# A convolution and state-space block on 8 cores: the last 33 frequencies turned through DRAM instead of by TensorE, and the setup's DMAs in another order

## The chip, the cores and the metric

The kernel runs on the 8 cores of one Trainium2 chip, one batch row per core, with no exchange between them. The time is that of the slowest core, in microseconds of the device (us). TensorE (PE) multiplies, VectorE (DVE), ScalarE (ACT) and GpSimd (POOL) work on elements, and SyncE (SP) issues most DMAs. Matrices lie in SBUF, products in PSUM, and what goes in or out in DRAM. ACT issues DMAs too, in a queue of its own.

## What is computed

For each batch row, x has 64 channels (C), 161 frequencies (F) and 400 time steps (T). Cut to what matters here:

```
u = x as (B*T, C, F)
y = causal convolution of u along C with a kernel K per frequency     # S4D
y = gelu(y + u * Dskip)
y = Wout @ y + bout                     # 161 -> 322, over the frequencies
y = y[:161] * sigmoid(y[161:])
x = y + x
g = sigmoid(Wg @ layernorm(x) + bg)     # over channels
x = Wi @ x + bi
y = conv(layernorm(x * g), Wc)          # 3 taps over the frequencies
```

The two layernorms are over channels and frequencies together, for each time step. The time steps do not depend on each other.

## The kernel before

The time axis is cut into 4 chunks of 100 steps (TK). The S4D convolution runs as products of x with a Toeplitz matrix, one per pair of frequencies (81 pairs, in 21 groups of 4, the last of one pair). Its kernel K is built in the setup: the lags are summed on PE, copied by ACT into `kpad` in six parts, stored by SP in `kdram`, and read back in Toeplitz form by `toeplitz(part)` into `toep` in seven parts of two DMAs each. In chunk 0 all 21 groups follow the setup; their x comes in the ring `xring` (groups 0 to 6) and in two large loads `x_first[1]` (7 to 13) and `x_first[2]` (14 to 20).

Every chunk then has three stages.

Mixing (function `mixing` on ACT; loops of 16 groups i of LG = 4 channels on each engine). Wout contracts over the 161 frequencies, which must stand on partitions, while the results of gelu, `z`, have time on partitions. So PE turns `z` in two pieces: the first 128 frequencies (L806), and the last 33 (L815). All products that need full precision are split in a high and a low part, so the 33 frequencies make three sets of rows: high, low, high again, with two rows of ones for the bias, together 101 rows (KR) in `zr`. ACT writes the two high parts (`last_parts`, L625 and L626), POOL subtracts for the low one (`low`, L503), PE turns them, ACT copies them from PSUM into `zrT` (L639). For the first 128, ACT copies the high part (L636) and DVE subtracts for the low one (L1230). Each group has two sub-steps s of two channels with 8 products each (L829, L830, L831, L834), to which ACT's sigmoid (L616), DVE's product (L1242), POOL's add to `x1` (L515) and DVE's statistics (L1222) belong. The banks of PSUM, `sig` and `glu` alternate between two sub-steps.

Gating (function `gating`; 21 groups g). PE turns `x1` (L853), multiplies with the gate weights in parts (L868 to L870) and adds the layernorm's factors (L879, L881); ACT evacuates (L657), applies the sigmoid (L665) and writes the next high gate weights (L607), POOL the low ones (L494); DVE makes the low part (L1260), the product (L1300) and statistics (L1293).

Last phase. v is normed (L700 on ACT, L1315 on DVE), turned (L919), scaled (L1327), split (L696, L541), convolved (L944), evacuated (L1212) and stored.

The S4D groups of the next chunk are put in between as fillers (`s4d`, L787; `gelu`, L598): two at the end of mixing, two and two in the first layernorm, four at the second one, the others in the last phase. Each engine runs in the order that is written. SP's order for a chunk is: four loads of x for the first round of the ring, three for the second, then steps 0 to 23, each with a store of the output (`store`, three steps behind) and the tokens of the next chunk for one group (`load_tokens`), and at steps 1, 10 and 11 further x loads. A DMA whose wait isn't met holds back all behind it on SP.

## Time and profile before

| | |
|---|---|
| Time, median of 3 runs | 681.87 us (681.08 to 683.37) |
| The profiled execution | 680.42 us, span of its slowest core 678.6 us |
| Spans of the 8 cores | 673.9 to 678.6 us |
| Busy of the span: PE, PE weight load, DVE, ACT, POOL | 91%, 87%, 68%, 66%, 60% |
| Mean granted TensorE clock per core | 0.982 to 0.987 of 2.4 GHz |
| DMA | 54.93 MB in 40252 packets, 81 GB/s on average |
| Chain that ended last, by engine | PE 74%, DVE 8%, POOL 6%, DMA 5%, issue 3%, ACT 3% |

All rows are of one execution on the slowest core. The chain that ended last is followed back from the last instruction, at each step to what released it. A timeline gives start and length, and in brackets how long the engine was idle before and what ended that. Matmuls are pipelined: one lasts longer than the distance to the next, so the distance between starts is what one costs.

### The profile page before, as it was taken

The page shows a single profiled execution, that of the slowest core. Times are in us where ns is not written, and L with a number is a line of the kernel's source. Part 1 is how long each engine was busy: PE and PEld are TensorE (multiplying, and loading weights), DVE is VectorE, ACT ScalarE, POOL GpSimd, SP SyncE. Part 2 cuts the span into 40 slices and gives each one's busy share as a digit, 9 for nine tenths or more (in the row PEclk, how much of TensorE's full clock was granted, in tenths as well). Part 3 has the DMA queues.
Part 4 walks back from the last instruction along what each step waited for, and adds up shares of the span by engine and source line. Part 5 has one row for each costly group of instructions (what it writes and reads, how often), then busy time and mean ns, then how long its engine had stood idle before and what let it go on. Part 6 is the DMA issues. An engine that isn't in the chain of part 4 may idle for free.

```text
span 678.6 us, 13868 instructions; the slowest of 8 cores (673.9 to 678.6 us)
## 1 busy us (share of the span) xinstructions
PE 619.7 (91%) x4848; PEld 592.5 (87%) x4848; DVE 459.9 (68%) x1008; ACT 451.2 (66%) x977; POOL 409.1 (60%) x469
## 2 busy tenths in 40 slices
PE   1819898999989999999899999999899999899898
PEld 1319898899889999999889999899889999899887
DVE  7830475768775577678775577678775577678775
ACT  8505776678767676678766766588766676388553
POOL 1230499746466599656375599566375599466364
PEclk9957999999999999999999999999999999999999
DMA  7948700110077510100077600100086300000023
GB/s 182 246 91 142 173 1 2 33 41 2 1 218 221 167 59 1 50 26 1 1 238 218 205 5 1 50 25 2 1 256 215 108 1 1 1 1 2 1 109 137
DMA packets 40252, 54.93 MB, mean 81 GB/s; under 512 B 17766, under 2 KB 29760, under 8 KB 39728
## 3 DMA queue, kind: packets, MB, share of 16 engines
q1 hardware_dynamic: 40064, 51.16, 26.4%
q10 hardware_dynamic: 120, 2.89, 1.9%
q8 instruction: 39, 0.64, 0.4%
q14 instruction: 29, 0.24, 0.1%
HBM read 37.11 MB, written 16.93 MB: 80 GB/s over the span
## 4 chain that ended last, share of the span: by engine, by line
PE 74%; DVE 8%; POOL 6%; DMA 5%; issue 3%; ACT 3%; SPq 1%; DVEq 0%; POOLq 0%; ACTq 0%
PE ps L944 13%; PE ps L787 8%; PE ps L868 6%; PE ps L869 5%; PE ps L870 5%; PE ps L829 5%; PE ps L834 4%; POOL x L515 4%; PE ps L830 4%; PE ps L831 4%; PE ps L853 4%; PE ps L919 4%; DMA kdram<-z 3%; PE ps L815 3%; PE ps L806 3%
## 5 line engine op out<-in xcount | busy, mean ns | idle before, releaser
L515 POOL TENSOR_TENSOR x<-x,turn 100x322 f32<-100x322 f32 x128 | 159.2, 1266 | 19.2 <-DVE turn L1242 18.6
L494 POOL TENSOR_TENSOR gates<-G,gates 64x256 fp32r<-64x256 f32 x168 | 119.6, 712 | 82.9 <-ACT gates L607 75.9
L541 POOL TENSOR_TENSOR parts<-turn,parts 128x400 fp32r<-128x400 f32 (+1 forms) x84 | 85.8, 1025 | 63.2 <-ACT parts L696 62.1
L1242 DVE TENSOR_TENSOR turn<-ps,turn 100x322 f32<-100x322 f32 x128 | 63.2, 494 | 62.1 <-ACT turn L616 61.8
L616 ACT ACTIVATE turn<-ps 100x322 f32<-100x322 f32 x128 | 56.4, 441 | 66.8 <-PE ps L834 66.2
L868 PE MATMUL ps<-gates,parts 128*100 128x256 f32 x324 | 95.2, 294 | 1.5 <-DVE x L1300 1.0
L869 PE MATMUL ps<-gates,parts 128*100 128x256 f32 x324 | 91.0, 281 | 0.0
L870 PE MATMUL ps<-gates,parts 128*100 128x256 f32 x324 | 90.5, 279 | 0.0
L787 PE MATMUL ps<-toep,xring 128*100 128x128 f32 x542 | 71.1, 284 | 20.8 <-DMA toep<-kdram 17.4
L829 PE MATMUL ps<-Wh,parts 128*100 128x322 f32 x256 | 83.7, 327 | 1.3 <-DVE turn L1242 0.8
L787 PEld LDWEIGHTS ps<-toep,xring 128*100 128x100 f32 x542 | 64.9, 175 | 22.5 <-issue 19.8
L1327 DVE TENSOR_TENSOR turn<-ps,w1c 128x400 f32<-128x400 f32 (+1 forms) x84 | 46.9, 558 | 50.7 <-PE ps L919 46.1
L834 PE MATMUL ps<-Wr,parts 101*100 101x322 f32 x256 | 79.9, 312 | 0.0
L830 PE MATMUL ps<-Wl,parts 128*100 128x322 f32 x256 | 79.7, 311 | 0.0
L696 ACT ACTIVATE parts<-turn 128x400 fp32r<-128x400 f32 (+1 forms) x84 | 44.3, 528 | 53.1 <-DVE turn L1327 52.7
L831 PE MATMUL ps<-Wh,parts 128*100 128x322 f32 x256 | 79.6, 311 | 0.0
L944 PE MATMUL ps<-parts,Wself_h 128*128 128x400 f32 x168 | 63.7, 379 | 5.9 <-DVE turn L1212 4.6
L607 ACT ACTIVATE gates<-G 64x256 fp32r<-64x256 f32 x168 | 67.6, 402 | 2.0
L1300 DVE TENSOR_TENSOR x<-ps,turn 100x512 f32<-100x512 f32 (+1 forms) x84 | 56.2, 669 | 17.1 <-ACT turn L665 7.5
L598 ACT ACTIVATE z<-ps 100x512 f32<-100x512 f32 (+1 forms) x84 | 49.5, 611 | 26.9 <-DMA kdram<-z 16.2
L657 ACT ACTIVATE parts<-ps 128x400 fp32r<-128x400 f32 (+1 forms) x84 | 41.1, 495 | 35.4 <-PE ps L853 35.4
L1222 DVE BATCH_NORM_STATS2 stats<-x 100x6 f32<-100x322 f32 x128 | 62.0, 487 | 2.3 <-POOL x L515 2.3
(154 smaller groups left out, 1568.3 us busy)
## 6 DMA issues: line engine op xcount, KB each, us to landing
out_dram<-turn SPq DMA_DIRECT2D x80, 200.0 KB, 2.7
xring<-in_xc_dram SPq DMA_DIRECT2D x30, 400.0 KB, 5.0
x<-in_xt_dram SPq DMA_DIRECT2D x60, 192.0 KB
x<-in_xt_dram ACTq DMA_DIRECT2D x1, 2712.0 KB
toep<-kdram SPq DMA_DIRECT2D x8, 224.0 KB, 7.0
xring<-in_xc_dram SPq DMA_DIRECT2D x7, 200.0 KB, 5.0
G<-in_xc_dram SPq DMA_DIRECT2D x1, 1400.0 KB, 29.5
turn<-in_xc_dram SPq DMA_DIRECT2D x1, 1250.0 KB, 31.9
```

Source lines behind the costliest of these rows:

```text
L494: pool.tensor_tensor(gates[r, GL + at:GL + at + n, r], G[r, GP * g:GP * g + n, :], gates[r, GH + at:GH + at + n, r].bitcast(F32), ALU.subt ...
L515: pool.tensor_tensor(dst, dst, glu[s % 2][0:TK].rearrange("p c f -> p f c"), ALU.add).then_inc(residual_added, 1)
L541: pool.tensor_tensor(vl[:, g % VSLOTS, 0:n, :], vw[:, g % 2, 0:n, :], vh[:, g % VSLOTS, 0:n, :].bitcast(F32), ALU.subtract).then_inc(v_low ...
L787: ins = pe.matmul(ps[0:TK, conv_bank(j, g), P * i:P * i + P], x, toep[:, GP * g + i, :], start=True, stop=True)
L829: pe.matmul(o, zh[:, k, l, :], Wh[:, :], start=True, stop=False)
L830: pe.matmul(o, zh[:, k, l, :], Wl[:, :], start=False, stop=False)
L831: pe.matmul(o, zl[:, k, l, :], Wh[:, :], start=False, stop=False)
L834: ins = pe.matmul(o, zrT[0:KR, k, l, :], Wr[:, :], start=False, stop=True)
L868: pe.matmul(o, x1h[:, k % 2, i, :], high, start=(i % 2 == 0), stop=False, skip_group_check=True)
L869: pe.matmul(o, x1h[:, k % 2, i, :], low, start=False, stop=False, skip_group_check=True)
L870: ins = pe.matmul(o, x1l[:, k % 2, i, :], high, start=False, stop=False, skip_group_check=True)
L944: ins = pe.matmul(cols, w[:, :], v.rearrange("p n t -> p (n t)"), start=(m == 0), stop=(m == len(work) - 1), skip_group_check=True)
```

## The change

In chunk 0 nothing of the mixing stage changes. For chunks 1 to 3 the last 33 frequencies (five groups, 16 to 20) are computed first of all S4D groups (`unit_group`), with the Toeplitz matrix as the weights and x as the moving side, so that the result has (frequency of the pair, channel) on partitions and time along the row, in `rest_z`. ACT makes the high part of two groups at a time (`rest_highs`, after gating groups 4 and 11), POOL the low part of each (`rest_low`), and SP stores high, high and low in `zdram`, 3 stores for each two groups and 3 for the last pair, 9 in a chunk. A store of two groups has 1024 pieces of 400 B. `zdram` has the rows of `zrT` as its first axis, with 13 rows of ones, written once. For mixing, `load_rest` reads 4 channels as 112 rows x 1600 B into one of three slots; the first two loads are issued at step 14 of the chunk before, the third at the start of the chunk ahead of the x loads, the others behind the first four of these; load i waits until ACT has copied slot i - 3. ACT copies from the slot into `zrT`, in place of the copy from PSUM. PE's 64 transposes of the rest, ACT's two copies and POOL's subtraction go in these chunks. The x ring's units are cut as 2, 2, 1, 2 groups instead of 2, 2, 2, 1.

In the setup, the six parts of the lags are stored by ACT, each right behind its copy. SP issues the x of groups 7 to 13 and then the tokens of frequencies 104 to 160; each Toeplitz part follows as its lags are stored, and the x of groups 14 to 20 is loaded behind the sixth Toeplitz part. ACT no longer issues the tokens of 48 to 160 early; it issues those of 48 to 103 after the gelu of group 13.

```diff
+def unit_group(j, u):
+    if j == 0:
+        return u
+    return FIRST_REST + u if u < REST_UNITS else u - REST_UNITS
...
+            def store_rest(j, b):
+
+                if b == 0 and j > 1:
+                    for i in range(NLG - RSLOTS, NLG):
+                        sp.wait_ge(rest_in[i % RSLOTS], rest_loads(j - 1, i))
+                for kind, src, ready in ((0, rest_h, rest_highs_ready), (2, rest_h, rest_highs_ready), (1, rest_l, rest_lows_ready)):
+                    sp.wait_ge(ready, REST_UNITS * (j - 1) + 2 * b + 2)
+                    row = HR * kind + 4 * GP * b
+                    sp.dma_start(bass.AP(zdram.tensor, row * C * TK, [[TK, P], [2 * C * TK, 2 * GP], [1, TK]]),
+                                 src.bitcast(F32).rearrange("p s n t -> p (s n) t")).then_inc(rest_stored, 16)
+
+            def store_last_rest(j):
+
+                for kind, src, ready in ((0, last_h, rest_highs_ready), (2, last_h, rest_highs_ready), (1, last_l, rest_lows_ready)):
+                    sp.wait_ge(ready, REST_UNITS * j)
+                    row = HR * kind + HR - 1
+                    sp.dma_start(bass.AP(zdram.tensor, row * C * TK, [[TK, C], [1, TK]]), src.bitcast(F32)).then_inc(last_rest_stored, 16)
+
+            def load_rest(j, i):
+
+                if j == 1 and i == 0:
+                    sp.wait_ge(rest_ones_stored, 16)
+                if i == 0:
+                    sp.wait_ge(rest_stored, 16 * 6 * j)
+                    sp.wait_ge(last_rest_stored, 16 * 3 * j)
+                if i < RSLOTS:
+                    sp.wait_ge(rest_evacuated, NLG * j)
+                else:
+                    sp.wait_ge(rest_evacuated, NLG * j + i - RSLOTS + 1)
+                if i == 2:
+                    sp.wait_ge(out_stored[1], stored(j, 0))
+                sp.dma_start(rest_rows[i % RSLOTS][0:KR_LOADED], zdram[:, LG * i:LG * i + LG, :])\
+                  .then_inc(rest_in[i % RSLOTS], 16)
 
...
+            def load_x_first(r):
+
                 q0 = r * XSLOTS * GP
                 n_pairs = min(XSLOTS * GP, PAIRS - q0)
                 sp.dma_start(x_first[r][:, 0:n_pairs, :], xc[0, :, q0:q0 + n_pairs, :]).then_inc(first_x_in[r], 16)
+
+            load_x_first(1)
+            for r0, r1 in zip(TOKEN_ROWS, TOKEN_ROWS[1:]):
+                sp.dma_start(x1[r0:r1, F_MID:F, :], xt[0, r0:r1, F_MID:F, :]).then_inc(first_tokens_in, 16)
...
             for k in range(NKCH):
-                hs = slice(KCH * k, min(HN, KCH * (k + 1)))
-                sp.wait_ge(lags_evacuated, k + 1)
-                sp.dma_start(kdram.rearrange("(h q) l -> q h l", q=HQ)[:, hs, :], kpad[0:HQ, hs, :]).then_inc(lags_stored[k], 16)
-                if k == KFIRST:
+                if k == 0:
                     toeplitz(0)
-                    toeplitz(1)
-            for part in range(2, len(TOEP_PARTS)):
-                toeplitz(part)
+                toeplitz(k + 1)
+                if k == NKCH - 2:
+                    load_x_first(2)
 
             sp.wait_ge(gate_rows_ready, 1)
             for a, n in ((0, P), (1, FPAD - P)):
...
                 more = j + 1 < NCHUNK
+                if j:
+                    load_rest(j, 2)
                 if more:
                     for u in range(len(XUNITS)):
                         load_x(j + 1, 0, u)
+                if j:
+                    for i in range(RSLOTS, NLG):
+                        load_rest(j, i)
+                if more:
                     for u in range(len(XUNITS) - 1):
                         load_x(j + 1, 1, u)
+                    store_rest(j + 1, 0)
+                    store_rest(j + 1, 1)
+                    store_last_rest(j + 1)
                 for step in range(NG + 3):
+                    if more and step == BLOCKS_AT:
+                        load_rest(j + 1, 0)
+                        load_rest(j + 1, 1)
                     if more and step == 1:
                         load_x(j + 1, 1, len(XUNITS) - 1)
                     for u, (slot, n) in enumerate(XUNITS):
...
+            def rest_low(j, u):
+
+                pool.wait_ge(rest_highs_ready, REST_UNITS * (j - 1) + u + 1)
+                if u == REST_UNITS - 1:
+                    low, high, whole = last_l, last_h, rest_z[0:C, RLAST, :]
+                else:
+                    low, high, whole = rest_l[:, u % 2], rest_h[:, u % 2], rest_z[:, GP * u:GP * u + GP, :]
+                pool.tensor_tensor(low, whole, high.bitcast(F32), ALU.subtract).then_inc(rest_lows_ready, 1)
+
...
+                    low(0)
+                    low(1)
                 for i in range(NLG):
-                    if i + 2 < NLG:
+                    if j == 0 and i + 2 < NLG:
...
+                            for b, steps in enumerate(REST_LOWS_AT):
+                                if not tail and g in steps:
+                                    rest_low(j + 1, 2 * b + steps.index(g))
...
-            act.wait_ge(weights_in, 16 * 7)
-            for r0, r1 in zip(TOKEN_ROWS, TOKEN_ROWS[1:]):
-                act.dma_start(x1[r0:r1, F_EARLY:F, :], xt[0, r0:r1, F_EARLY:F, :]).then_inc(first_tokens_in, 16)
...
+                hs = slice(KCH * k, KCH * k + n)
+                act.wait_ge(lags_evacuated, k + 1)
+                act.dma_start(kdram.rearrange("(h q) l -> q h l", q=HQ)[:, hs, :], kpad[0:HQ, hs, :]).then_inc(lags_stored[k], 16)
...
+            def rest_highs(j, b):
+
+                act.wait_ge(gelu_done, NG * j + 2 * b + 2)
+                if b == 0:
+                    act.wait_ge(mixing_done, NSUB * j)
+                else:
+                    act.wait_ge(rest_stored, 16 * (6 * (j - 1) + 3 * b))
+                act.activation(rest_h, rest_z[:, 2 * GP * b:2 * GP * b + 2 * GP, :].rearrange("p (s n) t -> p s n t", s=2),
+                               ACT.Copy).then_inc(rest_highs_ready, 2)
+
...
-                        act.wait_ge(rest_transposed, NLG * j + i + 1)
-                        act.activation(zrT[0:KR, i % 2, :, :],
-                                       ps[0:KR, i % 2, 0:LG * TK].rearrange("p (l t) -> p l t", l=LG),
-                                       ACT.Copy).then_inc(rest_evacuated, 1)
-                        if i + 2 < NLG:
-                            last_parts(i + 2)
+                        if j == 0:
+                            act.wait_ge(rest_transposed, i + 1)
+                            act.activation(zrT[0:KR, i % 2, :, :],
+                                           ps[0:KR, i % 2, 0:LG * TK].rearrange("p (l t) -> p l t", l=LG),
+                                           ACT.Copy).then_inc(rest_evacuated, 1)
+                            if i + 2 < NLG:
+                                last_parts(i + 2)
+                        else:
+                            act.wait_ge(rest_in[i % RSLOTS], rest_loads(j, i))
+                            act.activation(zrT[0:KR, i % 2, :, :], rest_rows[i % RSLOTS][0:KR], ACT.Copy).then_inc(rest_evacuated, 1)
...
+                if g == TOKENS_AT:
+                    for r0, r1 in zip(TOKEN_ROWS, TOKEN_ROWS[1:]):
+                        act.dma_start(x1[r0:r1, F_EARLY:F_MID, :], xt[0, r0:r1, F_EARLY:F_MID, :]).then_inc(first_tokens_in, 16)
...
                     pe.wait_ge(out_bias_ready, 1)
-                if j and g in LN2_BANKS:
+                if j and u in LN2_BANKS:
                     pe.wait_ge(gated_ready, NG * (j - 1) + NG - 1)
-                before = conv_bank_before(j, g)
+                before = conv_bank_before(j, u)
                 if before is not None:
                     pe.wait_ge(gelu_done, NG * j + before + 1)
                 for i in range(pairs_of(g)):
-                    x = xring[:, g % XSLOTS, i, :] if j or g < XSLOTS else x_first[g // XSLOTS][:, GP * (g % XSLOTS) + i, :]
...
-                        pe.wait_ge(rest_lows_ready, NLG * j + i + 1)
-                        if i == (1 if j else 0):
-                            pe.wait_ge(ones_set, j + 1)
-                        if i >= 2:
-                            pe.wait_ge(rest_evacuated, NLG * j + i - 1)
-                        for c in range(LG):
-                            ins = pe.transpose(ps[0:KR, i % 2, TK * c:TK * c + TK], zr[0:TK, (i + 1) % 2, c, :],
-                                               ident[0:TK, 0:TK])
-                        ins.then_inc(rest_transposed, 1)
+                        if j == 0:
+                            pe.wait_ge(first_lows_ready, i + 1)
+                            if i == 0:
+                                pe.wait_ge(ones_set, 1)
+                            if i >= 2:
+                                pe.wait_ge(rest_evacuated, i - 1)
+                            for c in range(LG):
+                                ins = pe.transpose(ps[0:KR, i % 2, TK * c:TK * c + TK], zr[0:TK, (i + 1) % 2, c, :],
+                                                   ident[0:TK, 0:TK])
+                            ins.then_inc(rest_transposed, 1)
```

## Rows read from the trace of the kernel before

**Rows 1.** The page, part 1: busy us (share of the span) and instructions of each engine.

```profile
PE 619.7 (91%) x4848; PEld 592.5 (87%) x4848; DVE 459.9 (68%) x1008; ACT 451.2 (66%) x977; POOL 409.1 (60%) x469
```

**Rows 2.** Windows by stage, chunk 1: length, busy us per engine, PEclk, DMA share, GB/s.

```profile
229.60:282.30 52.70, 51.91 (x402) 50.95 (x401) 36.73 (x82) 34.26 (x94) 46.24 (x47) 1.00 0.12 40
282.30:334.30 52.00, 50.21 (x442) 48.83 (x442) 39.50 (x72) 41.15 (x85) 26.04 (x37) 1.00 0.09 25
```

**Rows 3.** The chain in order of time, setup and chunk 0: start us, us, what.

```profile
24.05 18.98 DMA kdram<-z
...
47.69 7.21 DMA toep<-kdram
54.94 16.55 PE ps L787 x136
...
193.31 4.87 DMA out_dram<-turn
```

**Rows 4.** Windows of the setup.

```profile
0.00:27.00 27.00, 12.10 (x53) 7.46 (x54) 20.98 (x117) 18.84 (x25) 2.70 (x7) 1.00 0.88 211
27.00:43.00 16.00, 4.79 (x16) 0.87 (x14) 12.93 (x39) 3.45 (x6) 7.02 (x10) 0.72 0.67 159
43.00:67.00 24.00, 17.80 (x121) 17.14 (x122) 0.68 (x1) 8.86 (x14) 2.50 (x1) 0.69 0.70 123
```

**Rows 5.** DMA issues by line: issuer, count, KB each, us from issue to landing.

```profile
out_dram<-turn SPq DMA_DIRECT2D x80, 200.0 KB, 2.7
xring<-in_xc_dram SPq DMA_DIRECT2D x30, 400.0 KB, 5.0
...
toep<-kdram SPq DMA_DIRECT2D x8, 224.0 KB, 7.0
...
turn<-in_xc_dram SPq DMA_DIRECT2D x1, 1250.0 KB, 31.9
```

**Rows 6.** Timeline of POOL: start us, us, instruction [idle before <-releaser].

```profile
78.79 2.50 POOL L515 TENSOR_TENSOR x<-x,turn 100x322 f32<-100x322 f32 x2 [3.14 <-DVE turn L1242]
```

**Rows 7.** Timeline of PE, two groups of channels in the mixing of chunk 1.

```profile
255.60 0.51 PE L806 MATMUL ps<-ident,z 100*128 100x100 f32 x4
255.95 0.52 PE L815 MATMUL ps<-ident,turn 100*101 100x100 f32 x4
...
258.68 0.51 PE L806 MATMUL ps<-ident,z 100*128 100x100 f32 x4
```

**Rows 8.** Groups of instructions by line: busy us, mean ns of one, idle before.

```profile
L515 POOL TENSOR_TENSOR x<-x,turn 100x322 f32<-100x322 f32 x128 | 159.2, 1266 | 19.2 <-DVE turn L1242 18.6
...
L1242 DVE TENSOR_TENSOR turn<-ps,turn 100x322 f32<-100x322 f32 x128 | 63.2, 494 | 62.1 <-ACT turn L616 61.8
...
L616 ACT ACTIVATE turn<-ps 100x322 f32<-100x322 f32 x128 | 56.4, 441 | 66.8 <-PE ps L834 66.2
```

**Rows 9.** Timeline of DVE, the start of the mixing of chunk 1.

```profile
230.75 0.57 DVE L1230 TENSOR_TENSOR parts<-ps,parts 128x400 fp32r<-128x400 f32 x1 [0.69 <-ACT parts L636]
```

**Rows 10.** Timeline of SP's DMA queue, the start of the mixing of chunk 2.

```profile
384.20 1.85 SPq L370 DMA_DIRECT2D xring<-in_xc_dram  x4
```

**Rows 11.** Window at the start of the mixing of chunk 2.

```profile
384.00:391.00 7.00, 7.00 (x54) 6.98 (x55) 3.96 (x9) 4.61 (x13) 5.67 (x6) 1.00 0.64 214
```

**Rows 12.** Timeline of ACT, the mixing of chunk 2, z of the third group.

```profile
385.68 0.51 ACT L636 ACTIVATE parts<-ps 128x400 fp32r<-128x400 f32 x1
```

**Rows 13.** Timeline of ACT, one group of the gating of chunk 1.

```profile
296.82 0.51 ACT L657 ACTIVATE parts<-ps 128x400 fp32r<-128x400 f32 x1 [0.36 <-PE ps L853]
297.35 0.69 ACT L665 ACTIVATE turn<-ps,rstd 100x512 f32<-100x512 f32 x1
```

**Rows 14.** Timeline of DVE, the same group.

```profile
298.07 0.69 DVE L1300 TENSOR_TENSOR x<-ps,turn 100x512 f32<-100x512 f32 x1
```

**Rows 15.** Timeline of PE, the same group.

```profile
298.91 0.33 PE L868 MATMUL ps<-gates,parts 128*100 128x256 f32 x1
```

More of the change, by code:

```diff
@@ L43 @@
 KR = 3 * HR + 2
+KR_LOADED = 112
+RSLOTS = 3
+FIRST_REST = H0 // (2 * GP)
+REST_UNITS = NG - FIRST_REST
+RPAIRS = (HR + 1) // 2
+REST_HIGHS_AT = (4, 11)
+REST_LOWS_AT = ((5, 7), (13, 15))
+BLOCKS_AT = 14
+assert REST_UNITS == 2 * len(REST_HIGHS_AT) + 1
 LG = 4
@@ L140, in conv_seq_program @@
         zr = piece(OEND + 4 * F, "p (s c k) -> p s c k", s=2, c=LG, k=KR)
+        zrest = sb("zrest", [P, LG * TK])
+        rest_rows = [a.rearrange("p (l t) -> p l t", l=LG)
+                     for a in (zrest[:, :], turn[:, OEND + 2 * GP * TK:OEND + 3 * GP * TK], turn[:, GP * TK:2 * GP * TK])]
+        ones = zrest[0:C, 0:TK]
+        RLAST = 2 * GP * (REST_UNITS - 1) // 2
+        rest_z = zt[:, C * H0:C * H0 + RPAIRS * TK].rearrange("p (n t) -> p n t", n=RPAIRS)
+        rest_h, rest_l = groups_in(4, 2), groups_in(6, 2)
+        last_h, last_l = (zt[0:C, C * H0 + at * TK:C * H0 + (at + 1) * TK].bitcast(F32R)
+                          for at in (RPAIRS, RPAIRS + 1))
         sig = piece(OEND, "p (s c f) -> p s c f", s=2, c=2, f=F)
@@ L390, in _ @@
                 sp.dma_start(g_src[:, to:to + width], packed[:, at:at + width]).then_inc(gate_source_in, 16)
-            for r in range(1, XROUNDS):
+            def load_x_first(r):
                 q0 = r * XSLOTS * GP
@@ L684, in gating @@
                         gate_high(j, g - 2 + GSLOTS)
+                    if not tail and g in REST_HIGHS_AT:
+                        rest_highs(j + 1, REST_HIGHS_AT.index(g))
             def last_phase(j):
@@ L1206, in _ @@
             dve.memset(zr[:, :, :, 3 * HR:KR], 1.0).then_inc(ones_set, 1)
+            dve.memset(ones, 1.0).then_inc(rest_ones_set, 1)
             def evacuate(j, q):
```

116 lines of the change are left out of this document (79 added, 37 removed).

## The prediction

> **What bounds the kernel now.** I read the page first. TensorE (PE) is busy for 619.7 of 678.6 us [rows 1], so time can be won only where PE works or where it stands idle. The windows by stage say the same of chunk 1: in the mixing stage (229.6 to 282.3) PE is busy 51.91 of 52.70 us, in the gating stage 50.21 of 52.00 [rows 2]. The chain in order of time shows the other place, the setup: the store of the lags to DRAM takes from 24.05 to 43.05, the first Toeplitz loads follow, and only from 54.94 to 71.49 do the S4D products run without a gap [rows 3]. In these 24 us from 43 to 67 the granted clock averages 0.69 and the DMA share 0.70 [rows 4]. So there are two kinds of gain: PE instructions of mixing that vanish, and the idle time ahead of the S4D products of chunk 0. The sum is made against the profiled execution, 680.42 us (span 678.6, slowest core); the median of the three runs, 681.87, is 1.45 above it.
>
> **Part 1, setup.** Before, the lags' stores stand in SP's queue behind the loads of x for groups 7 to 20, the last of which lands 31.9 us after its issue [rows 5], that is at 42.8, just ahead of the 43.05 at which the first store counts as landed [rows 3]. At the same time ACT's queue brings 2.83 MB of tokens. By the windows 27 x 211 = 5.70 MB have moved by 27 us and 16 x 159 = 2.54 MB more by 43 [rows 4]. Afterwards this front holds 1.1 MB of parameters, 1.4 of x for groups 0 to 6, 1.4 for groups 7 to 13 and 1.46 MB of tokens, 5.4 MB; at the same rate it is through at 26 us, and the first lag store, on ACT's queue since 24.1, should land near 27. What comes next is bound by DMA: 2.65 MB of Toeplitz loads and 1.25 MB of x. The stretch 43 to 67 moved 24 x 123 = 2.95 MB at a share of 0.70 [rows 4], so such pieces run between 123 GB/s (as they did) and 176 (fully loaded): 15 to 21.5 us. I take 16, plus 6 for x at 214 GB/s [rows 11], plus 2 for the tokens that ACT now issues after group 13, plus 1.5 to land: the last Toeplitz part is in at 52.5 and the last 3.5 groups of S4D take 3 us: the products end at 55.5, at 57.5 with 2 us for small waits and for a low clock at the start. Before it was 71.49 [rows 3]. That is **-14**. The other cover is the tokens: the first residual add began at 78.79 [rows 6], 7.3 us after the products, and now 1.2 MB of tokens are issued only behind the gate rows' stores, near 57; with 5.6 us to move at the same 214 and 1 to land they arrive at 63.6, when the add wants to start at 64.8. Bound: if bytes flow at the mean of the first 67 us, 11.2 MB/67 us = 167 GB/s, the 12.4 MB that the first add needs are in at 74, and the gain is 5. The other end is -18 (Toeplitz at 176, no low clock).
>
> **Part 2, mixing of chunks 1 to 3.** Per group of 4 channels PE does 4 transposes of z, 4 of the rest and 16 products. The timeline gives the group 258.68 - 255.60 = 3.08 us and its first transposes 255.95 - 255.60 = 0.35 [rows 7]; the second four are of the same size and take 0.34 too, which leaves 2.39 for 16 products, 0.149 each. Without the second four the group needs 2.74. Does another engine come up first? The slots of PE's banks make a ring of two sub-steps: 8 products 1.19, some 0.2 for the last one to come through, sigmoid 0.44, gating product 0.49 [rows 8], and some 0.15 of semaphores, 2.5 us, still under 2.74. POOL's two adds take 2.53 [rows 8], and its subtraction (one a group) goes, so it has 0.2 left. ACT loses two copies a group, and its evacuation of PSUM becomes a copy from SBUF of the same size. So PE stays the bound. The first two groups gain nothing: their second transposes ran while PE waited for DVE's first low part, which starts at 230.75 behind ACT [rows 9] and whose inputs are not moved. So 14 x 0.344 = 4.8 a chunk, **-14.4** for three.
>
> **Part 3, the loads of the rest.** 16 loads of 179 KB a chunk, three slots. In steady flow a load is issued when ACT has copied group i-3 and is wanted 3 x 2.74 - 0.4 = 7.8 us later; 200 KB stores land in 2.7, 400 KB loads in 5.0 [rows 5]; so they are hidden. The start is not. SP reaches the third load only after the last store of the chunk before, at 384.2 in chunk 2, where now four x loads are issued in 1.85 us [rows 10]; the 1.4 MB of these are moved by 391 (7 x 214 = 1.5 MB) [rows 11]. The third load would be issued at 384.2 and land at 387.2 (3 us, between 2.7 and 5.0), the fourth queue behind x and land at 391 to 391.5. ACT takes z of group 2 at 385.68 [rows 12] and of group 3 3.08 later, at 388.76, and would want the rest at 386.1 and, 0.35 earlier, at 389.0. It stands for 1.1 and for 2.3 us; behind it on ACT are the sigmoids of the sub-steps, for which DVE and then PE wait. After PE's spare time of the ring (2.74 against 2.5, and the banks ahead) 0.4 and 1.5 us stay. **+4.3**: 1.9 in chunks 1 and 2, 0.5 in chunk 3, which loads no x. Bounds 0 and 12 (each wait in full, once more on x at 5 us).
>
> **Part 4, gating stages of chunks 0 to 2.** ACT gets two copies of 128x800, twice the 128x400 of 0.51 [rows 12], some 0.9 each, and POOL four subtractions; POOL is busy 26.04 of 52.00 here [rows 2], so its part is covered. ACT's is not: its evacuation starts at 296.82 after 0.36 of idle and its sigmoid at 297.35 [rows 13], DVE's product ends at 298.07 + 0.69 = 298.76 [rows 14], and PE's products begin at 298.91 [rows 15], right behind. ACT has that 0.36 of idle a group, so 0.5 of each copy reaches PE: 6 x 0.5 = **+3**, bounds 0 and 6. The second copy waits for the first three stores. These are 1024 pieces of 400 B each, 410 KB; Toeplitz loads of 896 pieces of 256 B land in 7.0 [rows 5] in a crowd. Two are issued when the copy at group 4 is done, the third 6.8 us later, and the copy at group 11 is 7 x 2.28 = 16 us away. At 3 us each all are in 12 us after the copy: no wait; what it costs if they are slower is the second rival. SP only waits here, as it does before, until the first transposes of the last phase.
>
> The Trainium skill (DMA: Bandwidth & Descriptors, Specifications) speaks against these stores: it puts the least size for line rate at 512 B, with a read-modify-write below, and the pieces are of 400 B. No row before shows a 400 B store. By that rule the stores are slow, which is the second rival.
>
> **Part 5, small ones.** The last phase gets x loads 0.4 MB ahead of its tokens and stores, and 0.36 MB of rest loads at step 14. In chunk 0 the chain already waits 4.87 us for the first output store [rows 3]; 0.4 MB more ahead of it at 214 GB/s are 1.9 us, of which I let 1.5 reach PE. In chunks 1 and 2 the same store has slack. **+1.5**, bounds 0 and 5. Rest groups of S4D move 100 columns instead of 128: at most 17 x 2 x 0.024 = 0.8 us a chunk, most of it in stretches where PE waits anyhow: 0. Moving the group of one pair from last to fifth is neutral for PE.
>
> **Sum.** -14 - 14.4 + 4.3 + 3 + 1.5 = -19.6: 660.8 for an execution such as the profiled one; I give **661.5** for the median.
>
> **Rivals.**
> 1. The waits are absorbed: ACT's copies fall in idle time and the third and fourth loads land before they are wanted. For it: the 0.36 of idle a group on ACT [rows 13]; against it: the queue of x in [rows 10, 11]. -14 - 14.4 + 1 = 653; with a setup gain of 16, **651**.
> 2. Stores of 400 B are slow. At 7.0 us each, as the Toeplitz loads, two end 14 us after the copy and the third at 21, 5 us after group 11; ACT waits, and behind it the sigmoids of all later groups, so PE stops about 4 us less its slack, 3 x 3.3: **671**.
> 3. The setup gains little, as the tokens of the first add hang on the same DMA engines: gain 5 instead of 14: **670.5**.
> 4. Slower: the ring of three slots is bound by the turn-around of its loads. With L from issue to landing a group takes (L + 0.8)/3. That is hidden up to L = 7.4, equals the old 3.08 at 8.5, and eats the whole forecast gain over 39 groups when each is 0.5 us above 2.74, at L = 8.9. At L = 10 it is 3.6 x 39, 33 us more: **694**. Against it: 5.0 for loads of twice the size [rows 5]; for it: 31.9 in a crowd.
> 5. The time doesn't change: rivals 2 and 3 together and 3 us more of stalls at the loads: **683**.
>
> **How the numbers follow.** The forecast 0.55, rival 1 0.15, rival 2 0.12, rival 3 0.10, rival 4 0.05, rival 5 0.03. The range has to reach rivals 1 to 3: **651 to 673**. This kernel's measurement tells 0.3% (2 us) from no change. Faster by more: 0.55 + 0.15 + 0.12 + 0.10 = 0.92; within: 0.03; slower: 0.05.
>
> **What would show it.** Part 1: the kdram store in the chain falls from 18.98 to about 3 us, the first S4D product is near 31, the last near 57, the first add near 65. Part 2: groups of 2.74 in the middle of a mixing stage, and stages some 3 us shorter than 52.7. Part 3: ACT's copy from the loaded rows idles on DMA for 1 and 2 us at groups 2 and 3, nowhere else. Part 4: PE idles by 0.5 us after groups 4 and 11, and nothing waits for the zdram stores. What would make it wrong most easily: the rate of the Toeplitz loads, the place of the loads in SP's queue, and the time of the 400 B stores.

## The result, and the profile after

| | before | after |
|---|---|---|
| median on the same chip, us (13 runs each) | 681.75 | 685.64 |
| range, us | 680.24 to 685.86 | 682.11 to 692.78 |
| profiled execution, us (its span) | 680.42 (678.6) | 687.52 (685.7) |

The ratio is 1.0044, with a 95% interval of 1.0026 to 1.0063: the kernel became 3 us slower, where 661.5 was forecast. (In a few executions the cores of one die or both run at a lower granted clock and take longer; the medians and ratios here and below leave them out.) The work that was to vanish has vanished. The page of after, its busy line and its last part (line or buffers, issuer, count, KB each, us from issue to landing), answers to [rows 1] and [rows 5]:

```profile
PE 614.3 (90%) x4656; PEld 585.8 (85%) x4656; DVE 456.7 (67%) x1006; ACT 432.1 (63%) x890; POOL 400.7 (58%) x436
...
out_dram<-turn SPq DMA_DIRECT2D x80, 200.0 KB, 2.9
xring<-in_xc_dram SPq DMA_DIRECT2D x30, 400.0 KB, 5.6
...
zdram<-parts SPq DMA_DIRECT2D x18, 400.0 KB, 6.0
turn<-zdram SPq DMA_DIRECT2D x30, 175.0 KB, 2.3
zrest<-zdram SPq DMA_DIRECT2D x18, 175.0 KB, 2.3
toep<-kdram SPq DMA_DIRECT2D x8, 224.0 KB, 6.8
...
turn<-in_xc_dram SPq DMA_DIRECT2D x1, 1250.0 KB, 12.5
```

192 matmul instructions are gone, yet PE is busy only 5.4 us less in a span that is 7.1 us longer: it stands idle for 12.5 us more. To see where, I read from POOL's timelines of all eight cores when the residual adds of each chunk begin and end, and cut the span there. Means over the eight cores, in us ("mixing" is first to last add; "gating and last" runs from the last add to the first add of the next chunk):

| | first add | mixing 0 | gating and last 0 | mixing 1 | g. and l. 1 | mixing 2 | g. and l. 2 | mixing 3 | rest | span |
|---|---|---|---|---|---|---|---|---|---|---|
| before | 76.3 | 52.3 | 102.8 | 48.3 | 103.2 | 48.3 | 102.9 | 48.3 | 94.6 | 677.1 |
| after | 76.8 | 52.6 | 104.7 | 48.8 | 104.7 | 48.6 | 103.8 | 44.1 | 95.9 | 680.0 |

Three things stand in it. The setup gained nothing. The mixing of chunk 3, which loads no x beside it, gained 4.2; that of chunks 1 and 2 gained nothing. And the stages between got 1 to 2 us longer each. (Two expectations below count otherwise. The 107.3 of experiment 8 sets the mark of the last add 3.8 us earlier: it is 103.5 here. The 55.4 and 52.3 of experiment 1 start the mixing stage 4.3 us before its first add: they are the 51.1 and 48.0 of the profiled core here.)

**Setup.** The chain of after in order of time (start us, us, what), against [rows 3], and its windows, against [rows 4]:

```profile
23.84 7.38 DMA kdram<-z
...
46.47 2.12 SPq L470
...
49.26 16.68 DMA toep<-kdram
...
65.98 5.46 PE ps L940 x24
```

```profile
0.00:26.00 26.00, 11.72 (x49) 7.59 (x50) 20.75 (x116) 18.70 (x24) 2.70 (x7) 1.00 0.83 208
26.00:31.30 5.30, 5.30 (x20) 1.05 (x18) 4.14 (x11) 1.60 (x3) 1.75 (x3) 1.00 0.11 26
31.30:43.00 11.70, 5.56 (x24) 4.99 (x24) 9.01 (x30) 3.16 (x5) 5.49 (x8) 0.64 0.59 106
43.00:55.00 12.00, 10.76 (x91) 10.55 (x89) 1.14 (x1) 7.17 (x12) 2.28 (x1) 0.93 0.98 184
55.00:72.00 17.00, 10.07 (x50) 9.55 (x50) 1.95 (x2) 3.62 (x7) 0.00 (x0) 0.70 0.84 184
```

The first lag store is in at 31.2 instead of 43.05, as the change wants it. But while it is on its way the DMA engines stand nearly still (0.11 from 26 to 31.3; the same stretch of before had 0.97), and what was taken out of the front, 1.25 MB of x and 1.34 MB of tokens, now meets the Toeplitz loads after 46. PE's timeline shows who pays (start us, us, instruction, idle before it):

```profile
35.75 2.00 PE L940 MATMUL ps<-toep,xring 128*100 128x128 f32 x8 [4.18 <-DMA toep<-kdram]
39.70 7.95 PE L940 MATMUL ps<-toep,xring 128*100 128x128 f32 x48 [1.96 <-DMA toep<-kdram]
47.48 6.28 PE L940 MATMUL ps<-toep,G 128*100 128x128 f32 x56
59.05 4.20 PE L940 MATMUL ps<-toep,turn 128*100 128x128 f32 x24 [5.28 <-issue]
65.98 5.87 PE L940 MATMUL ps<-toep,turn 128*100 128x128 f32 x26 [2.74 <-DMA toep<-kdram]
```

The S4D products begin 11 us earlier and end where they ended, near 72 (71.7 before, 71.9 after). On the way they stand first for 5.3 us, then for 2.7 on the last Toeplitz part. The profile names nothing for the first of these waits; the x of groups 14 to 20, issued at 46.5 and in 12.5 us later, at 59.0, ends just as it does. Up to 72 us after has moved 5.41 + 0.14 + 1.24 + 2.21 + 3.13 = 12.1 MB, and before, summed in the same windows, 12.0.

**Mixing of chunks 1 and 2.** ACT's timeline at the start of chunk 1, and SP's queue (L451 loads the rest, L411 x):

```profile
238.86 0.54 ACT L784 ACTIVATE parts<-turn 101x400 fp32r<-101x400 f32 x1 [1.21 <-DMA turn<-zdram]
...
246.67 0.54 ACT L784 ACTIVATE parts<-zrest 101x400 fp32r<-101x400 f32 x1 [6.23 <-DMA zrest<-zdram]
```

```profile
235.53 0.37 SPq L451 DMA_DIRECT2D turn<-zdram  x1
235.95 2.02 SPq L411 DMA_DIRECT2D xring<-in_xc_dram  x4
238.01 0.43 SPq L451 DMA_DIRECT2D zrest<-zdram  x1
```

The load for group 3 stands behind 1.4 MB of x; the chain has it at 8.64 us:

```profile
238.01 8.64 DMA zrest<-zdram
```

PE feels it, and while it stands the granted clock drops (PE's timeline, then windows: length, busy us of PE, PEld, DVE, ACT, POOL, PEclk, DMA share, GB/s):

```profile
248.21 0.56 PE L983 MATMUL ps<-Wh,parts 128*100 128x322 f32 x1 [4.87 <-DVE turn L1397]
...
252.59 0.71 PE L959 MATMUL ps<-ident,z 100*128 100x100 f32 x4
...
255.51 0.51 PE L959 MATMUL ps<-ident,z 100*128 100x100 f32 x4
```

```profile
242.00:246.00 4.00, 1.34 (x11) 1.14 (x9) 0.00 (x0) 0.00 (x0) 0.82 (x1) 1.00 0.62 189
246.00:248.00 2.00, 0.00 (x0) 0.00 (x0) 0.43 (x2) 1.33 (x4) 0.00 (x0) 0.54 0.05 17
248.00:250.00 2.00, 1.79 (x7) 1.82 (x8) 1.73 (x5) 0.69 (x2) 1.86 (x2) 0.50 0.50 114
250.00:252.00 2.00, 2.00 (x9) 2.00 (x8) 0.85 (x2) 0.44 (x1) 0.89 (x2) 0.50 0.18 65
252.00:254.00 2.00, 2.00 (x13) 1.96 (x13) 0.75 (x3) 1.11 (x3) 1.11 (x2) 0.75 0.00 0
```

At 0.50, the lower of the two levels (1.2 GHz), the 16 products of a group take 252.59 - 248.21 = 4.38 us instead of 2.4. So a wait of 4.9 costs nearly 7. In chunk 2 the same two waits are 1.58 and 3.35, and the granted clock is at 0.50 again in the window 404 to 406.

**Last phases of chunks 0 to 2.** DVE now waits for the place of an output block whose store is still under way (DVE's timeline of after, and the list of waits: us in total, times, longest):

```profile
357.41 0.57 DVE L1367 TENSOR_TENSOR turn<-ps,obias 128x400 f32<-128x400 f32 x1 [2.70 <-DMA out_dram<-turn]
```

```profile
ACT parts L784 <- DMA zrest<-zdram: 9.6, 2, 6.2
...
DVE turn L1367 <- DMA out_dram<-turn: 7.4, 6, 2.7
...
ACT parts L784 <- DMA turn<-zdram: 4.2, 3, 1.6
```

Before, the line of the output slots had 2.7 us in 3 waits. On cores without any such wait "gating and last" is 103.5 instead of 102.8: 0.7 us a chunk that no wait for a DMA explains, and that all eight cores have.

The traces of two undisturbed cores (core 0 of before, core 2 of after) show where it comes from. From the last add to the first transposes of the last phase they take 56.5 and 56.4 us, and from these to the last transposes 38.7 and 39.4. The second stretch, in chunk 0, with the S4D products in it (window, length, busy us and count of PE and of its weight loads, PEclk, DMA share, GB/s; L787 in before, L940 in after):

```profile
183.09:221.84 38.75, 10.61 (x82) 9.31 (x82) 1.00 0.74 220
```

```profile
182.57:222.02 39.45, 11.27 (x88) 9.97 (x88) 1.00 0.79 239
```

The group of one pair has left this stretch and a full group stands in its place: 6 products more, and 0.7 us. In the stretch ahead it is the other way round: the third step between two gating transposes falls from 3.87 to 3.20 us, as 6 products fewer stand in it. So this exchange costs nothing. But that stretch became only 0.15 shorter and not 0.7, for two other steps grew, from 2.33 to 2.58 and 2.60. They are those behind ACT's two doubled copies. PE's idle time there, on the profiled core, 2.7 us after the copies of 144.55 and 160.76:

```profile
147.27 0.33 PE L1022 MATMUL ps<-gates,parts 128*100 128x256 f32 x1 [0.21 <-DVE x L1455]
...
163.47 0.33 PE L1022 MATMUL ps<-gates,parts 128*100 128x256 f32 x1 [0.19 <-DVE x L1455]
```

Of the 0.7 a chunk, the two copies are thus 0.5. (This is read from the place of the longer steps; no run leaves the copies out.)

### The profile page after: what moved, and what is told of

Its sections match the earlier page's. It is cut to its first block, busy times and chain, and to the rows that moved or that the text cites. A ratio compares the mean times of both kernels' runs of the same rounds, so it can differ in the third digit from the quotient of the medians.

```text
span 685.7 us, 13421 instructions; the slowest of 8 cores (673.3 to 685.7 us)
## 1 busy us (share of the span) xinstructions
PE 614.3 (90%) x4656; PEld 585.8 (85%) x4656; DVE 456.7 (67%) x1006; ACT 432.1 (63%) x890; POOL 400.7 (58%) x436
## 4 chain that ended last, share of the span: by engine, by line
PE 63%; DMA 10%; DVE 9%; POOL 6%; ACT 5%; issue 4%; SPq 4%; DVEq 0%; ACTq 0%; POOLq 0%
PE ps L1098 11%; PE ps L1022 6%; PE ps L940 5%; PE ps L1023 5%; PE ps L1024 5%; PE ps L983 4%; PE ps L988 4%; PE ps L984 4%; PE ps L985 4%; POOL x L617 4%; DMA out_dram<-turn 4%; PE ps L1007 3%; PE ps L1073 3%; DMA toep<-kdram 2%; PE ps L959 2%
## 5 line engine op out<-in xcount | busy, mean ns | idle before, releaser
L983 PE MATMUL ps<-Wh,parts 128*100 128x322 f32 x256 | 84.6, 330 | 12.7 <-DVE turn L1397 9.9
L839 ACT ACTIVATE parts<-turn 128x400 fp32r<-128x400 f32 (+1 forms) x84 | 44.2, 526 | 61.8 <-DVE turn L1482 61.2
L985 PE MATMUL ps<-Wh,parts 128*100 128x322 f32 x256 | 80.6, 315 | 0.0
L940 PE MATMUL ps<-toep,xring 128*100 128x128 f32 x440 | 58.0, 284 | 9.5 <-DMA toep<-kdram 6.1
L806 ACT ACTIVATE turn<-ps,rstd 100x512 f32<-100x512 f32 (+1 forms) x84 | 55.9, 671 | 10.1 <-PE ps L1035 8.4
L1415 DVE TENSOR_TENSOR parts<-ps,parts 128x400 fp32r<-128x400 f32 (+1 forms) x84 | 46.5, 558 | 23.3 <-ACT parts L798 23.2
L940 PEld LDWEIGHTS ps<-toep,xring 128*100 128x100 f32 x440 | 52.7, 176 | 10.9 <-issue 8.6
```

Of the source, the lines that this page charges most:

```text
L940: ins = pe.matmul(ps[0:TK, conv_bank(j, u), P * i:P * i + P], x, toep[:, GP * g + i, :], start=True, stop=True)
L983: pe.matmul(o, zh[:, k, l, :], Wh[:, :], start=True, stop=False)
L985: pe.matmul(o, zl[:, k, l, :], Wh[:, :], start=False, stop=False)
```

## The experiments

**1. The loads of groups 2 to 4 ahead of x.** Against after:

```
                 if j:
-                    load_rest(j, 2)
+                    for i in range(2, 5):
+                        load_rest(j, i)
...
-                    for i in range(RSLOTS, NLG):
+                    for i in range(5, NLG):
                         load_rest(j, i)
```

> The changed kernel with the loads of the rest for groups 3 and 4 issued ahead of the four x loads instead of behind them. Theory: what mixing lost at its start is the fourth load queued behind 1.4 MB of x. Then ACT's waits of 6.2 us (chunk 1) and 3.4 us (chunk 2) for it fall below 1 us, the granted clock no longer falls to half at that place, mixing of chunks 1 and 2 shortens from 55.4 and 52.3 us to 48 to 50, and the time is about 9 us below that of the changed kernel, some 676. Rival: the loads are slow by themselves (their source is DRAM just written, 448 pieces of 400 B a load); then the same waits of 3 to 6 us appear with the loads in front, and the time stays near 685.

676.51 us, ratio to before 0.9924 (0.9896 to 0.9952). The 6.2 us wait is gone; ACT's timeline has this in its place:

```profile
240.84 0.54 ACT L785 ACTIVATE parts<-turn 101x400 fp32r<-101x400 f32 x1 [0.52 <-DMA turn<-zdram]
```

Mixing of chunks 1 to 3 is 43.7, 44.2 and 43.8 (means over the cores) against 48.3 before. The order in SP's queue was worth 8 us (ratio 1.0044 to 0.9924).

**2. The x loads of the third round spread over the last phase.** Against after:

```
-                        if more and step == (before - LEAD if before >= EARLY else 1):
+                        if more and step == (5, 8, 10, before - LEAD)[u]:
```

> The changed kernel with the four x loads of the third ring round at steps 5, 8, 10 and 11 of the last phase instead of 1, 1, 1 and 11. Theory: the last phases lose 8.3 us because 1.4 MB of x stand ahead of the first output stores; then the wait of DVE for the first output store (2.7 us in chunk 1) goes, the clock stays up, the last phases of chunks 0 to 2 come back to 42.1 us or less, and the time is 7 to 9 us below the changed kernel, about 677. Rival: it is the sum of all DMA traffic of the last phase (output, tokens, x, rest) that delays the stores; then the wait moves to a later store and the time falls by less than 3 us.

687.2 us, 1.0064 (1.0040 to 1.0089), no better than after; the rival came. In chunk 1 DVE's wait has moved from the fifth block of the last phase to the seventh:

```profile
356.17 0.57 DVE L1367 TENSOR_TENSOR turn<-ps,obias 128x400 f32<-128x400 f32 x1 [2.38 <-DMA out_dram<-turn]
```

**3. The setup's late tokens issued after group 20 instead of 13.** Against after: `TOKENS_AT = 20`.

> The changed kernel with ACT's tokens for frequencies 48 to 103 issued after the gelu of group 20 instead of group 13. Theory: these 1.4 MB on ACT's queue share the DMA engines with the last x and Toeplitz loads, and push the last Toeplitz part from near 58 to 66 us; then the last S4D product of chunk 0 ends at 61 to 65 instead of 71.4, and the first residual add waits for the tokens and starts near 70 instead of 78.6: 5 to 9 us less. Rival: the Toeplitz loads and x alone take until 65; then nothing moves, and the tokens come later, so that the first add is later than 78.6 and the time rises by 0 to 4 us.

690.41 us, 1.0114 (1.0098 to 1.0131). The last Toeplitz part lands at 57.7 in the mean of the cores instead of 64.3 in after, and the products end at 64.1 instead of 69.1; then POOL stands (profiled core, where they end at 65.2):

```profile
80.12 2.47 POOL L617 TENSOR_TENSOR x<-x,turn 100x322 f32<-100x322 f32 x2 [10.77 <-DMA x<-in_xt_dram]
```

So the order only chooses what is last: Toeplitz parts in after, the tokens here. The first add is at 78.3 in the mean, 1.5 us later than in after.

**4. The setup part of the change alone**, in the kernel before (new load order, lags stored by ACT, late tokens by ACT after group 13):

> The kernel before with the setup part of the change alone (lags stored by ACT, SP's DMAs in the new order, tokens after group 13); mixing, gating and last phase as before. By the trace of the changed kernel the setup gains nothing: the last S4D product of chunk 0 at 71.4, time within 2 us of before. Rival, the forecast: 14 us less, about 668, if what ate the gain there belongs to the rest part.

683.61 us, 1.0013 (0.9997 to 1.0029), the first add at 77.0 in the mean of the cores (before 76.3). As a whole this part changes nothing that can be measured; experiment 11 takes it apart.

**5. All tokens back in front.** Against experiment 1, ACT's late tokens go into SP's load ahead of the lags:

```
-                sp.dma_start(x1[r0:r1, F_MID:F, :], xt[0, r0:r1, F_MID:F, :]).then_inc(first_tokens_in, 16)
+                sp.dma_start(x1[r0:r1, F_EARLY:F, :], xt[0, r0:r1, F_EARLY:F, :]).then_inc(first_tokens_in, 16)
```

> As rest_first, and the tokens of frequencies 48 to 103 are issued by SP with those of 104 to 160, ahead of the Toeplitz loads, instead of by ACT after group 13. In rest_first the DMA engines are nearly idle from 26 us until the first lag store has landed at 31. Theory: the first residual add needs a fixed 12.4 MB, and what sets it is the time in which the DMA engines stand idle; filled with 1.4 MB, the Toeplitz loads begin 1 to 2 us later, the last one lands near 60, the last S4D product ends near 63 and the first add is at 70 to 72 instead of 74 to 81: about 6 us less than rest_first, 670. Rival: the lag stores share the engines and land as much later as the front is longer (38), and the first add stays where it is: 676.

676.77 us, 0.9922 (0.9907 to 0.9937), the time of experiment 1. Its chain:

```profile
23.84 14.10 DMA kdram<-z
```

1.34 MB more in front let the lags land 6.7 us later (38.0 against 31.2 in after), and the time stays. The 6 us that were expected did not come, the rival did.

**6. Fewer bytes.** Against experiment 1, ACT's late tokens aren't loaded at all (POOL clears their place, and the wait counts two loads less).

> As rest_first, but the tokens of frequencies 48 to 103 of chunk 0 (1.4 MB) are not loaded; GpSimd clears that part of x1 instead, in time in which it is idle. Theory, that the setup is bound by the bytes ahead of the first add: the last S4D product ends at 60 to 63 and the first add is at 68 to 71 on all cores, 6 to 8 us earlier. Rival, that the order of the chain (lags, Toeplitz, 21 groups) or the low clock sets it: less than 2 us.

669.87 us, 0.9815 (0.9786 to 0.9844); the first add is at 70.9 in the mean of the cores against 77.2, 6.3 us earlier, though not the 68 to 71 expected of every core: it is 68.2 to 73.1. 1.34 MB at the 208 GB/s of the first window are 6.4 us. The products end at 63.8, as in experiment 3, where the same tokens were only out of their way; what is gained here beyond that is POOL's wait for the tokens.

**7. Tokens of the next chunk three steps later in the last phase.** Against experiment 1:

```
-                    if more and step < NG:
-                        load_tokens(j + 1, step)
+                    if more and step >= 3:
+                        load_tokens(j + 1, step - 3)
```

> As rest_first, with the tokens of the next chunk issued three steps later in the last phase, behind the output store of the same step. Theory: the output stores of the first steps land late because 0.6 MB of tokens more and the x loads stand ahead of them; the waits of VectorE for a free output slot (1.6 to 1.8 us) go, and the last phases become 1 to 2 us shorter each: 672 to 674. Rival, as x_spread showed: the whole traffic is what counts, the wait moves to a later store, and the time stays at 676 or rises, since the tokens now reach into the mixing stage and into its loads of the rest.

679.74 us, 0.9971 (0.9948 to 0.9993): 3 us slower than experiment 1. "Gating and last" grew to 105.1, 105.6 and 106.0 from 104.6, 104.1 and 103.6 in the mean; its least value on any core was 103.5 and is 104.8. The lists of waits of the profiled core:

```profile
POOL x L618 <- DMA x<-in_xt_dram: 21.8, 3, 8.0
...
DVE turn L1368 <- DMA out_dram<-turn: 0.7, 1, 0.7
```

The wait for output slots is nearly gone, but POOL's adds now wait for the tokens, which they didn't in experiment 1.

**8. An eighth of the stores.** Against experiment 1, the large stores of the high and low parts of chunks 2 and 3 write one of the eight pieces of each channel:

```
-                    sp.dma_start(bass.AP(zdram.tensor, row * C * TK, [[TK, P], [2 * C * TK, 2 * GP], [1, TK]]),
-                                 src.bitcast(F32).rearrange("p s n t -> p (s n) t")).then_inc(rest_stored, 16)
+                    n = 2 * GP if j == 1 else 1
+                    sp.dma_start(bass.AP(zdram.tensor, row * C * TK, [[TK, P], [2 * C * TK, n], [1, TK]]),
+                                 src.bitcast(F32).rearrange("p s n t -> p (s n) t")[:, 0:n]).then_inc(rest_stored, 16)
```

> As rest_first, but for chunks 2 and 3 only one in eight of the 400 B pieces of each large store to zdram is written (the rest of zdram stays as chunk 1 left it). Theory: the stores of 400 B cost nothing in gating, since no engine waits for them; gating and last phase of chunks 1 and 2 keep their length on the undisturbed cores (107.3), and the time stays within 1 us of rest_first. Rival: the stores of the neighbouring cores slow the output stores of a core in its last phase; then the extra 1 to 3 us of chunks 1 and 2 over 107.3 go on every core, and the time falls by 2 to 4 us.

675.60 us, 0.9917 (0.9894 to 0.9940), within 1 us of experiment 1. "Gating and last" of chunks 1 and 2 is 103.5 on nearly every core, the fixed 0.7 above before and no more. So the large stores of these two chunks cost some 1 us at most, and the 0.7 isn't theirs.

**9. The load of group 2 ahead of the last output stores.** Against after, with groups 3 and 4 ahead of x as in experiment 1:

```
+                    if more and step == NG + 2:
+                        load_rest(j + 1, 2)
                     if step >= 3:
                         store(j, step - 3)
```

> The changed kernel with the loads of the rest for groups 3 and 4 ahead of the x loads (as rest_first), and the one for group 2 issued at step 23 of the chunk before, ahead of the last output store, which waits for mixing. Theory: in rest_first ACT still waits 1.2 to 1.6 us for group 2 at each start of mixing, of which 0.4 to 1 reaches TensorE; this wait goes, and the time falls by 1 to 2 us below rest_first, to 675. Rival: TensorE's slack covers it, and the time stays at 676.5.

672.9 us, 0.9876 (0.9856 to 0.9897), 3 us under experiment 1, of which the mixing stages account for 1.8: they are 43.4, 43.4 and 43.1 here.

**10. The same, with one 200 KB load of x (third round, third unit) at step 9 of the last phase instead of step 1**: `(1, 1, 9)[u]` in the place of `1`.

> As rest2_early, with the one x load of 200 KB that the new cut of the ring put at step 1 (slot 4 of the third round) moved to step 9. Theory: 0.2 MB less ahead of the first output stores saves 0.5 to 1 us a chunk in the waits for an output slot, 1 to 3 us in all: 673. Rival, as in x_spread: the wait only moves, the time stays that of rest2_early.

670.24 us, 0.9834 (0.9820 to 0.9848). The list of waits has for the output slots, in experiment 9 and here:

```profile
DVE turn L1370 <- DMA out_dram<-turn: 5.2, 5, 1.9
```

```profile
DVE turn L1370 <- DMA out_dram<-turn: 2.2, 2, 1.7
```

One load moved wins 3 us here, where three moved, in experiment 2, won nothing; but that was in another kernel, with the late loads of mixing still in it. Over the eight cores the three "gating and last" shrank by 1.6 us in sum. The profiled cores of the two lists are not the same one.

**11. The lags stored by ACT, nothing else**, in the kernel before:

```
-                sp.wait_ge(lags_evacuated, k + 1)
-                sp.dma_start(kdram.rearrange("(h q) l -> q h l", q=HQ)[:, hs, :], kpad[0:HQ, hs, :]).then_inc(lags_stored[k], 16)
...
+                hs = slice(KCH * k, KCH * k + n)
+                act.wait_ge(lags_evacuated, k + 1)
+                act.dma_start(kdram.rearrange("(h q) l -> q h l", q=HQ)[:, hs, :], kpad[0:HQ, hs, :]).then_inc(lags_stored[k], 16)
```

> The kernel before, with the six lag stores issued by ACT instead of SP and nothing else changed: the same 8.2 MB are in flight. tokens_front showed the first lag store land at 38 where 6.8 MB stood ahead and the changed kernel at 31 where 5.4 did, both on ACT's queue. Theory, that what is in flight decides and not the queue: it lands at 41 to 44 as before (43.05), and the time is that of before within 1 us. Rival, that a queue of its own lets it pass (the forecast's picture): it lands 5 us earlier or more.

679.24 us, 0.9968 (0.9956 to 0.9979). The chain:

```profile
23.60 18.89 DMA kdram<-z
```

The store is issued in time, on a queue on which no x stands, and lands at 42.5, where before it landed at 43.05; in the mean of the cores it is 40.7 against 42.3. So the traffic in flight decides nearly all of it. (The Trainium skill, DMA: Bandwidth & Descriptors, section "Issuing engines are not separate DMA queues", says that DMAs started by different engines run on the same 16 DMA engines and interleave; the trace agrees, with 18.9 us from issue to landing on ACT's queue and 19.0 on SP's.)

But the time fell by 2 us, where at most 1 was expected, and the first add is at 74.3 in the mean instead of 76.3. The interval lies wholly below that of experiment 4 (0.9997 to 1.0029), which has the new load order on top. So the setup's 0 is a sum: the stores on ACT's queue gain 2 us, and the new load order gives back 3.

**12. Experiment 10 with the setup's load order of before**, the lags still stored by ACT.

> As rest2_early_x, with the setup's loads in the order of the kernel before (both large x loads and all tokens up front, the latter by ACT); the lags are stored by ACT. By lags_by_act, whose first adds were at 72 to 77, and the changed kernel, whose first adds were at 74 to 80: the new order of loads is worth nothing or a little less than nothing. Theory: the first adds are at 72 to 77, and the time is 0 to 2 us below rest2_early_x, 668 to 670. Rival: the new order gains beside this mixing; then this one is 1 us or more slower than 670.2.

669.11 us, 0.9812 (0.9794 to 0.9830), the best of the kernels that compute all, 12 us under before. Its first add is at 73.4 in the mean of the cores against 75.4 in experiment 10 and 76.8 in after. The intervals of experiments 10 and 12 overlap: this pair alone shows neither a gain nor a cost of the new order; experiments 4 and 11 show a cost of 3 us.

## Why the prediction was wrong, point by point

**Setup, -14: wrong, it was 0.** The first step came in part: lags forecast for 27 landed at 31.2, and the first product, forecast near 31, came at 35.75. The step that failed is the one after: "the last Toeplitz part is in at 52.5". It landed at 65.9, 13.4 us later, in three parts of like size. The lags were 4.2 us late. The tokens that ACT issues after group 13 were put at 2 us; leaving them until after group 20 (experiment 3) brings the last part in 6.6 us earlier in the mean of the cores, so the term was 4.6 short. The other 4.6 are in the Toeplitz loads and x, put at 16 + 6 + 1.5. The last part alone took 16.7 us, as x and the tokens move at the same time; and the start is slow: from 31.3 to 43 only 106 GB/s flow, less than the 123 that I took as the least. SP waits for a lag store once, until 31.2, and then needs 18.0 us from its first Toeplitz issue to its last (49.26), before 17.8 (43.05 to 60.82). In both kernels some other issues stand among them, 2.1 us for x in after. What sets this pace no run shows; no order of loads changed it.

My own bound ("12.4 MB at 167 GB/s are in at 74, and the gain is 5") was nearer, and still too hopeful: bytes taken away moved the first add (experiment 6), while the new order of this change moved it by nothing or backwards (experiments 4 and 11). Rival 3 is the one that came, with a gain of 0 instead of 5. Rival 5 has the nearest number, 683, but half of it was rival 2, which did not come.

**Mixing, 2.74 us a group: right.** In after the transposes of z follow each other at 255.51, 258.23 and 260.96 on PE's timeline. Where the loads are in time a stage is 43.1 (experiment 9, chunk 3) against 48.3: -5.2 a chunk, against -4.8 forecast.

**Loads at the start of mixing, +4.3: mis-sized.** The places were right (groups 2 and 3 of channels, behind x), the sizes were not. Forecast were waits on ACT of 1.1 and 2.3 us, of which 1.9 would reach PE; they were 1.21 and 6.23 in chunk 1 and 1.58 and 3.35 in chunk 2. On the profiled core mixing took 51.1, 48.0 and 44.0 against the 43.1 that experiment 9 shows as possible: 8.0 + 4.9 + 0.9 = 13.8 lost. I had the load of group 3 land with the end of x, 7 us after SP gets to this place, counting x alone at 214 GB/s. In chunk 1 it was 11.1 us (235.53 to 246.65), in which 2.06 MB moved at 185 GB/s: beside the 1.4 MB of x above all the rest loads of groups 2 to 5, 0.7 MB, which SP issues around them. In chunk 2 it was 8.6. And I priced a stall at its length: the half clock behind it was nowhere in the sum of this stage.

**Gating, +3 with bounds 0 and 6: mis-sized, it was 1.6.** The stage as a whole hides it: in the profiled executions it takes 56.4 us from the last add to the first transposes of the last phase, and took 56.5 to 56.6 before. But six products have left it, and the steps behind ACT's two doubled copies are 0.25 and 0.27 longer: 0.5 a chunk, where 1.0 was forecast. The place was right, and PE idles there by 0.2 and not 0.5.

Rival 2 (slow 400 B stores) is half right. The stores are slow; in this stage, which moved 1 GB/s before, three of them take all of the DMA engines' time at less than half the rate that the loads at the start of the mixing of chunk 1 reach (profiled core of after; a packet counts whole in the window in which it starts, so a share can pass 1):

```profile
145.50:156.50 11.00, 10.79 (x97) 10.45 (x96) 9.03 (x15) 9.31 (x21) 8.73 (x12) 1.00 1.15 108
...
235.95:244.00 8.05, 6.84 (x50) 6.48 (x48) 3.65 (x8) 2.54 (x7) 4.97 (x4) 1.00 0.90 235
```

The Trainium skill (DMA: Bandwidth & Descriptors, Specifications) puts pieces of under 512 B below line rate. The trace agrees, with 108 GB/s at a share of 1.15 against 235 at 0.90. What didn't come is the wait for them, though it was near: in chunk 0 the third store lands at 160.65, and ACT's second copy starts at 160.76. Experiment 8 prices the large stores of two chunks at no more than 1 us.

**Last phases, +1.5 with bounds 0 and 5: the rest of the stages between, 4.0 in the mean of the cores and 7.5 on the profiled one.** By the table the stages between and the rest grew by 1.9 + 1.5 + 0.9 + 1.3 = 5.6, and by 9.1 on the profiled core; 1.6 of each are the copies. The step that failed is "in chunks 1 and 2 the same store has slack": DVE waits 1.8, 2.7 and 1.2 us for an output slot in the last phases of chunks 0, 1 and 2, and these phases are 2.3, 3.1 and 0.5 us longer than on a core without such waits. "Moving the group of one pair from last to fifth is neutral for PE" was right: 0.7 less in gating and 0.7 more in the last phase. For the 1.3 in the rest I have no cause; there the cores of before differ by 2 us among themselves (93.6 to 95.7).

**Together**, on the profiled cores, step by step against the sum of -19.6: setup 14 more than forecast; mixing -15.6 in place of -14.4; the loads at its start 13.8 in place of 4.3; gating 1.6 in place of 3; last phases 7.5 in place of 1.5. That is 14 - 1.2 + 9.5 - 1.4 + 6 = 26.9, and -19.6 + 26.9 = 7.3, where 685.7 - 678.6 = 7.1 was measured. The term that shrank PE's work was right; what the DMA engines would do with the rest of it was not.

## What to carry to other kernels

When work is moved from an engine to DMA, price the queue of the stage where its loads must start, not their steady flow: here the late loads cost 8.0 us in chunk 1 of the profiled core, where the transposes gained 5.2, and another order in SP's queue gave it back. Before reordering loads ahead of a point, sum the bytes that the point needs, divide by the rate that the trace shows, and look at how fast the issuing engine gets its loads out: if either fills the time, a new order only chooses what comes last. Price a stall of several us with the slower clock behind it. And when a stage keeps its length, look inside it: here a gain of 0.7 hid a cost of 0.5.

## What the runs showed of the hardware

A wait of PE of 4.9 us in the middle of a full stage came with a granted clock of 0.50 from 246 to past 252, and the next 16 products took 2 us more than usual. I had not expected the clock in the sum of this stage at all.

A small store on an empty queue of another engine lands with the traffic that is already in flight: 31.2, 38.0 and 42.5 us with about 5.4, 6.8 and 8.2 MB sent ahead of it (after, experiments 5 and 11). The queue on which it stood made 0.5 us of difference on the profiled cores, 1.6 in the mean of eight.

The 14 Toeplitz loads from DRAM, with pieces of 256 B, leave SP's queue over 16 to 17 us in the mean of the cores, from the first issue to the last, whether they start at 30.6, 37.7, 40.7 or 42.3 (after, experiments 5 and 11, before), and although SP waits for nothing in between in after.
